# The skipped general path of a cross-attention and FFN kernel: a loop over the batches on two engines in place of eight copies

### Which function is being tuned?

```python
def _L0_xattn_ref(x, w1, v1, w2):          # w1 = v1 = w2 = ctx_1024, (8, 120, 256)
    x1 = jnp.einsum('eth,efh->etf', x, w1)
    x2 = jnp.einsum('eth,efh->etf', x, v1)
    h = jax.nn.gelu(x1, approximate=True) * x2
    return jnp.einsum('etf,efh->eth', h, w2)

def _L0_ffn_ref(x, w1_w, w1_s, w2_w, w2_s, h1_w, h1_s, h2_w, h2_s, w3_w, w3_s):
    def _tlin(x, w, s):
        return jnp.einsum('bsi,oi->bso', x, w) * s
    h = jax.nn.silu(_tlin(x, w1_w, w1_s)) * _tlin(x, w2_w, w2_s)      # 256 -> 1024
    h = jax.nn.gelu(_tlin(h, h1_w, h1_s), approximate=False)          # 1024 -> 1024
    h = jax.nn.gelu(_tlin(h, h2_w, h2_s), approximate=False)          # 1024 -> 1024
    return _tlin(h, w3_w, w3_s)                                       # 1024 -> 256
x = x + _L0_xattn_ref(_layernorm(x, axis=-1), ctx_1024, ctx_1024, ctx_1024)
x = x + _L0_ffn_ref(_layernorm(x, axis=-1), ...)
```

### Which lines change?

On ScalarE and VectorE the Python loop that wrote the general path eight times is replaced by a loop that the engine's sequencer runs (`eng.Fori`), with the batch number `b` in a register; the values that semaphores are awaited for, such as `2 * b + 1`, are then worked out from that register. VectorE's body gains a memset of a new one-column tile `gz`. The general paths of TensorE, GpSimd and SyncE stay as eight copies. No instruction of the fast path is edited.

```diff
@@ -97,6 +97,7 @@
             gA = sb("gA", [128, 8, TB], f32, early)
             gB = sb("gB", [128, 8, TB], f32, early)
             gy = sb("gy", [128, 2, D], f32, early)
+            gz = sb("gz", [128, 1], f32, early)
@@ -827,7 +828,7 @@
             eng.wait_ge(s_ft, 1)
             v = eng.value_load(ft[0:1, 0:1].bitcast(i32))
             with eng.If(v != 0):
-                for b in range(NB):
+                with eng.Fori(0, NB) as b:
                     eng.wait_ge(g_tr, 2 * b + 1)
                     eng.activation(gxt[:, :, :], P[0][:, :].rearrange("p (c t) -> p c t", c=2), ACT.Copy).then_inc(g_xt, 1)
                     eng.wait_ge(g_s, b + 1)
@@ -1267,6 +1268,7 @@
                         for j in range(2):
                             eng.bn_stats(gst[:, j, :], gx[:, j, :]).then_inc(g_st, 1)
                         eng.wait_ge(g_st, 2 * n + 2)
+                        eng.memset(gz[:, :], 0.0)
                         for j in range(2):
                             agg = eng.bn_aggr(gmv[:, j, :], gst[:, j, :])
                         agg.then_inc(g_mv, 1)
```

### What does the profiler show before the change?

How to read it: one execution, slowest core, us unless ns; L and a number is a source line. 1 busy time by engine, 2 the same in 40 slices (tenths; PEclk the granted TensorE clock), 3 DMA queues, 4 the chain that set the end, 5 groups by cost and what they waited for, 6 DMA issues and landing times.

```text
span 321.5 us, 4932 instructions
## 1 busy us (share of the span) xinstructions
PE 314.1 (98%) x1628; PEld 227.2 (71%) x1628; DVE 265.1 (82%) x502; ACT 220.7 (69%) x369; POOL 59.4 (18%) x96
## 2 busy tenths in 40 slices
PE   8899999999999999999999999999999999999994
PEld 5799768774756667577898866876574756657693
DVE  4786996898896999998789494499899998998494
ACT  3557857783887857869825565978588975968740
POOL 5365010311110114114030003001121110220000
PEclk9999999999999999999999999999999999999999
DMA  6799999999999989998417055347599977877003
GB/s 209 255 206 252 207 261 304 345 340 405 323 341 418 295 301 250 331 258 203 137 66 261 3 196 194 135 130 260 197 282 278 415 236 296 206 188 196 0 34 107
DMA packets 31615, 74.91 MB, mean 233 GB/s; under 512 B 2145, under 2 KB 14177, under 8 KB 29025
## 3 DMA queue, kind: packets, MB, share of 16 engines
q0 software_dynamic: 21840, 52.43, 58.0%
q1 hardware_dynamic: 9744, 22.11, 20.1%
HBM read 71.39 MB, written 6.29 MB: 242 GB/s over the span
## 4 chain that ended last, share of the span: by engine, by line
PE 96%; DVE 1%; DMA 1%; ACT 0%; POOL 0%; issue 0%; DVEq 0%; POOLq 0%
PE P L1397 32%; PE P L1391 30%; PE P L1349 18%; PE P L1483 5%; PE P L1470 4%; PE P L1313 2%; PE P L1321 2%; PE P L1305 2%; DMA xs<-in_x 1%; PE P L1559 0%; POOL rs L465 0%; PE P L1552 0%; ACT xt L599 0%; DVE st L876 0%; PE P L1545 0%
## 5 line engine op out<-in xcount | busy, mean ns | idle before, releaser
L1397 PE MATMUL P<-TL,WR 128*128 128x512 f32 x448 | 107.3, 396 | 0.0
L1391 PE MATMUL P<-TH,WB 128*128 128x512 f16 x448 | 99.8, 379 | 0.0
L1397 PEld LDWEIGHTS P<-TL,WR 128*128 128x128 f32 x448 | 84.0, 188 | 18.4
L651 ACT ACTIVATE TH<-H 128x512 f16<-128x512 f32 x112 | 67.9, 624 | 22.3 <-DVE H L967 14.0
L1391 PEld LDWEIGHTS P<-TH,WB 128*128 128x128 bf16 x448 | 42.4, 98 | 53.1 <-issue 4.5
L974 DVE TENSOR_TENSOR TL<-H,TH 128x512 fp32r<-128x512 f32 x112 | 73.3, 684 | 7.0 <-ACT TH L651 4.4
L1349 PE MATMUL P<-X,W 128*128 128x512 f32 (+1 forms) x320 | 62.5, 351 | 0.0
L1349 PEld LDWEIGHTS P<-X,W 128*128 128x128 f32 x320 | 51.7, 189 | 7.6
L967 DVE TENSOR_TENSOR H<-H 128x512 f32<-128x512 f32 x64 | 41.8, 682 | 0.0
L945 DVE SCALAR_TENSOR_TENSOR H<-P,sc,SLY 128x512 f32<-128x512 f32 (+1 forms) x40 | 25.3, 637 | 18.2 <-PE P L1349 10.4
L672 ACT ACTIVATE H<-P 128x512 f32<-128x512 f32 x48 | 28.5, 594 | 13.4 <-DMA blocks_h<-H 5.1
(11 more groups left out here) (88 smaller groups left out, 257.5 us busy)
## 6 DMA issues: line engine op xcount, KB each, us to landing
WR<-blocks_h POOLq DMA_DIRECT2D x16, 1024.0 KB, 6.0
WR<-in_h POOLq DMA_DIRECT2D x11, 1024.0 KB, 8.9
WB<-blocks_h POOLq DMA_DIRECT2D x16, 512.0 KB, 5.3
WB<-in_h POOLq DMA_DIRECT2D x12, 512.0 KB, 7.2
H<-in_h POOLq DMA_DIRECT2D x8, 512.0 KB, 15.2
blocks_h<-H SPq DMA_DIRECT2D x4, 1024.0 KB, 8.2
SLY<-in_h SPq DMA_DIRECT2D x8, 512.0 KB, 5.1
SLY<-in_w SPq DMA_DIRECT2D x6, 512.0 KB, 7.6
```

The costliest lines, as they stand in the source:

```text
L651: eng.activation(TH[:, f % RING, :], operand(c, L, s, kk), ACT.Copy).then_inc(s_hi, 1)
L1391: return eng.matmul(bank(c, L, s, m)[:, :], WB[r % WRING][:, at:at + 128], TH[:, fill(c, L, s, kk) % RING, :], start=(not lower_first and ...
L1397: return eng.matmul(bank(c, L, s, m)[:, :], WR[r % WRING][:, at:at + 128], TL[:, fill(c, L, s, kk) % RING, :], start=(lower_first and s in ...
```

### How fast was the old version?

| | before |
|---|---|
| median of 3 runs | 323.63 us (323.51 to 323.74) |
| span of the profiled execution | 321.5 us |
| granted TensorE clock, mean | 1.000 |
| instructions in the trace | 4932 |
| PE busy | 314.1 us (98%) |
| DVE busy | 265.1 us (82%) |
| ACT busy | 220.7 us (69%) |
| POOL busy | 59.4 us (18%) |
| share of PE in the chain that ended last | 96% |
| DMA queue q14, kind instruction | 16 packets, 0.12 MB |
| DMA queue q8, kind instruction | 15 packets, 0.25 MB |

### What was expected?

The prediction took TensorE's chain to bound most of the span and VectorE's late drain its end; SyncE ending it instead saves 1.1 us, 323.6 - 1.1 = 322.5. It predicted 322.6 us, range 322.2 to 323.7, faster 0.76.

### Faster or slower?

The edit hardly moved the run time (-0.29%).

| | before | after |
|---|---|---|
| median | 323.63 us (323.19 to 324.15, 17 runs) | 322.38 us (321.95 to 323.94, 17 runs) |
| ratio | | 0.9971, 95% interval 0.9964 to 0.9978 |
| span of the profiled execution | 321.5 us | 320.2 us |
| PE busy | 314.1 us | 314.0 us |
| DVE busy | 265.1 us | 265.0 us |

The kernel is faster by 0.29% by the ratio, 1.25 us by the medians. The busy times of TensorE and VectorE are the same within 0.1 us: what changed lies behind the last arithmetic.

What follows compares the result with a forecast made beforehand.

Steps and rivals of the forecast that it cites:

- The chain of TensorE work is untouched: TensorE carries 96% of the chain of waits; the rewritten path lies behind a branch jumped over, so the chain stays.
- ScalarE's earlier drain buys nothing: At the kernel's end, ScalarE's jump from 314.0 to 316.4 (2.4 us) becomes short, with no gain in time.
- Both jumps should become short: ScalarE's 2.4 us and VectorE's 3.1 us from branch to drain should become short like GpSimd's 0.2 us.
- The program between branch and target becomes about an eighth as long in computing instructions: On ScalarE and VectorE, a loop makes the skipped path about an eighth as long, with some register work per wait.
- VectorE's short jump will be like GpSimd's, 0.2 us: VectorE, branching at 318.1, drains at about 318.1 + 0.2 = 318.3 in place of 321.2.
- The new end is SyncE's 320.1 + 0.3 = 320.4: SyncE drains last at 320.1; the span ends 0.3 us later, at 320.4 in place of 321.5, saving 1.1 us (0.34%).
- the sum: The span's new end: SyncE's final store begins at 318.0, waits 1.0 us to land, drain at 320.1, plus 0.3.

### Why was the prediction right?

**The main cause.** The kernel before ended with VectorE's jump over its skipped general path: 3.1 us from branch (318.1) to drain (321.2), when every other engine had drained by 320.1. With the loop the jump is 0.6 us, VectorE drains at 318.8, and the end passes to SyncE, which waits 0.8 us for the last store and drains at 320.0; the median went from 323.63 to 322.38 us. That the length of the skipped code is the cause, and not the loop, was shown from both sides. With 170 unused instructions put ahead of the loop on VectorE (219 in all, as against 217 before and 47 with the change), the branch-to-drain time was 3.0 us again and the kernel took 323.71 us against 323.58 (ratio 1.0001). With two plain copies and no loop on VectorE (59 instructions, six of the eight batches left out) the jump was 0.6 us and the kernel took 322.38 us.

**"The chain of TensorE work is untouched": right.** PE's busy time was 314.1 us before and 314.0 after.

**"ScalarE's earlier drain buys nothing": right.** ScalarE's jump fell from 2.4 to 0.4 us. With the loop on ScalarE alone the kernel took 323.58 us against 323.58 (1.0005, 0.9994 to 1.0016); with it on VectorE alone, 322.39 against 323.44 (0.9979, 0.9966 to 0.9992).

**"Both jumps should become short": right; what a long jump waits for was not shown.** VectorE's jump fell from 3.1 to 0.6 us, ScalarE's from 2.4 to 0.4. From 305 to 325 us, q14 moved 5 packets of 8 KB in the kernel before, 4 with either jump alone made short, 4 with the padded VectorE path of 219 instructions, and 3 in the three kernels where both were short. Each long jump of these two engines comes with exactly one packet more. VectorE's jump cost 0.6 us over 47 and over 109 instructions, 3.1 us over 217 and 3.0 over 219: a step, not a slope. But the added packet starts only 0.6 us behind the drain (321.8 against 321.2), so the engine did not wait for it. Two packets that every kernel has start between 319.3 and 319.7 and between 319.9 and 320.3 us; VectorE drained ahead of both with the short jump and behind both with the long one. The trace doesn't name the engine that a packet is for, and no run shows what VectorE does between its branch and its drain. What was shown is that the 3 us stand over 217 and 219 instructions of skipped code and not over 47, 59 and 109.

**"The program between branch and target becomes about an eighth as long in computing instructions": short enough, though with the register work it was about a quarter.** It went from 217 to 47 instructions on VectorE and from 241 to 62 on ScalarE. Nothing hung on it, since 109 instructions cost no more than 47.

**"VectorE's short jump will be like GpSimd's, 0.2 us": too small.** It was 0.6 us on VectorE and 0.4 us on ScalarE. This cost nothing, because SyncE drained 1.2 us after VectorE (320.0 against 318.8).

**"The new end is SyncE's 320.1 + 0.3 = 320.4": right in kind, a little high.** SyncE drained at 320.0 and the span ended at 320.2, so the profiled span fell by 1.3 us and the median by 1.25, where 1.1 us was forecast. The store's wait was 0.8 us in place of 1.0. The range of 322.2 to 323.7 us also held the unchanged 323.6, so a time inside it would not have told the forecast from no gain at all; the drains do.

**What the sum took as fixed: the landing of the last store.** SyncE's wait for it was read from one trace, 1.0 us, and it varies. In one profiled run of the kernel with the skipped path padded to 109 instructions it was 1.9 us: VectorE was through at 318.9, SyncE drained at 321.3, and the execution took 323.37 us, nearly the time before, with nothing wrong in the jump. Of the changed kernel's 17 runs, 11 took 321.95 to 322.48 us and 6 took 323.11 to 323.94 us. So the size of the median's gain is in part luck: it holds because the long runs were fewer than half. That is also why the ratio gives 0.29%, some 0.94 us (323.6 x 0.0029), while the medians differ by 1.25 us. Before the change such a late store was mostly hidden. With the loop on ScalarE alone the profiled run had a 1.9 us wait for the store and SyncE drained at 321.1, but VectorE came at 321.4 anyway, and the time was 323.53 us. Two waits that ended at nearly the same time had covered each other. That the 6 long runs of the changed kernel are of this kind is inferred from that one profile and the same two groups of times; none of those 6 was the profiled one. What makes the store land late is open, and nothing was run to find out. The traces show that the last store is not late alone: in the three profiled runs with a wait of 1.7 or 1.9 us, the four last stores took 2.4 to 2.6 us from issue to landing in the median and SyncE's slowest issue of them 0.88 to 1.01 us, in the four with a wait of 0.8 or 1.0 us it was 1.9 to 2.0 and 0.71 to 0.79 us.

### What carries over to other kernels?

A path that is never taken cost 3.1 us here between branch and drain, of which 1.1 us lay at the end of the span, because its engine was the last to jump over it. In another kernel, compare the time from each engine's final branch to its drain with the length of the code between, and shorten that code only on the engine whose drain ends the span. The most to be gained is the gap to the next engine's drain (here 321.2 - 320.1 = 1.1 us of VectorE's 3.1), and a variable wait that the old end had hidden, such as the landing of the last store, can take it back in some of the executions (6 of the changed kernel's 17 here took 323.11 to 323.94 us). A loop is one way to shorten skipped code and keep all of its work. Shorter straight code saved the same time; the two copies tried here left out six batches, so they show the cause and are no replacement.

### What did the runs show of the hardware that was not expected?

- The cost of VectorE's jump came in a step: 0.6 us over 47, 59 and 109 instructions, 3.0 to 3.2 us over 217 and 219, from a branch that follows the same fast path. TensorE's branch over 1,506 instructions has a record of 3.6 us, before and after, not much longer than VectorE's 3.1 us over 217; part of it runs beside TensorE's last matmuls (the branch starts at 315.3 us, they end at 317.0). Where between 109 and 217 the step lies, and whether the length or the place of the target sets it, was not tried.
- The q14 packet that a long jump adds starts 0.6 to 0.9 us behind the engine's drain (321.8 against 321.2 on VectorE, 317.0 against 316.4 on ScalarE in the kernel before), not inside the wait.
- A last store of 128 KB whose wait on SyncE's side is 0.8 us in one execution and 1.9 us in another of nearly the same program, with VectorE's drain at the same place within 0.1 us (318.8 and 318.9) and the store issued 0.2 us later (318.3 against 318.1).
- With short jumps in place, times fell into two groups about 1.2 us apart; the granted clock (0.996 to 1.000) does not tell them apart.
